# Cross-attention and LoRA feed-forward layer: the product with v for four heads at once, key-block sums of the denominators off TensorE, key projections in whole float32, new orders

**Trace summary.** One profiled execution on the slowest core, in us unless ns is written; L12 is line 12 of the kernel. 1 busy time (PEld: TensorE's weight loads), 2 busy tenths in 40 slices (PEclk: granted clock), 3 DMA queues, 4 the chain that ended last, 5 costly groups with the idle time before them and its releaser, 6 DMA issues.

```text
span 134.2 us, 2954 instructions; the slowest of 8 cores (131.9 to 134.2 us)
## 1 busy us (share of the span) xinstructions
PE 124.1 (92%) x1190; PEld 102.4 (76%) x1190; DVE 96.4 (72%) x203; ACT 56.7 (42%) x84; POOL 46.0 (34%) x55
## 2 busy tenths in 40 slices
PE   5978999999999999999997998499999889999991
PEld 5967978687777766977597965256977889899990
DVE  0437791298998599899999699959997995360711
ACT  3135957736746634387517372163433011102400
POOL 3230389246310860401990069600035504200000
PEclk9999999999999999999999999779999999999998
DMA  3799999500000000000097000000000000110011
GB/s 110 174 243 340 343 324 250 195 5 0 2 5 0 0 0 5 2 0 5 7 264 181 5 0 0 0 5 0 0 0 7 0 0 0 39 44 0 0 39 39
DMA packets 3885, 8.83 MB, mean 66 GB/s; under 512 B 560, under 2 KB 1072, under 8 KB 3872
## 3 DMA queue, kind: packets, MB, share of 16 engines
q1 hardware_dynamic: 3872, 8.65, 21.6%
HBM read 8.13 MB, written 0.52 MB: 64 GB/s over the span
## 4 chain that ended last, share of the span: by engine, by line
PE 67%; DVE 28%; issue 2%; ACT 1%; POOL 0%; POOLq 0%; DVEq 0%
DVE den_sum L737 8%; PE o_ps L549 8%; PE s_ps L535 6%; DVE s_ps L729 6%; PE g_ps L628 6%; PE g_ps L482 4%; PE g_ps L495 4%; PE o_ps L453 4%; PE g_ps L490 4%; PE o_ps L554 3%; PE g_ps L604 3%; PE s_ps L604 3%; PE g_ps L632 3%; PE g_ps L505 3%; PE g_ps L512 2%; PE g_ps L508 2%
## 5 line engine op out<-in xcount | busy, mean ns | idle before, releaser
L729 DVE SCALAR_TENSOR_TENSOR s_ps<-s_ps,bound 128x1024 f32<-128x1024 f32 x16 | 19.4, 1226 | 7.0 <-PE s_ps L535 6.9
L369 POOL TENSOR_TENSOR oT_lo<-o_raw,oT_hi 128x512 fp32r<-128x512 f32 x7 | 9.0, 1287 | 29.5 <-ACT oT_hi L389 29.5
L423 ACT ACTIVATE exp_s<-s_ps 128x1024 f32<-128x1024 f32 x16 | 16.3, 1022 | 4.7 <-DVE s_ps L729 4.2
L549 PE MATMUL o_ps<-exp_s,v 128*32 128x256 f32 x256 | 18.0, 400 | 0.2 <-issue 0.2
L737 DVE TENSOR_TENSOR den_sum<-den_T 64x8 f32<-64x8 f32 x32 | 17.5, 547 | 0.8
L549 PEld LDWEIGHTS o_ps<-exp_s,v 128*32 128x32 f32 x256 | 6.9, 112 | 6.3 <-issue 2.4
L554 PE MATMUL o_ps<-exp_s,ones 128*32 128x256 f32 x128 | 10.2, 390 | 0.0
L389 ACT ACTIVATE oT_hi<-o_raw 128x512 fp32r<-128x512 f32 x8 | 5.0, 628 | 10.1 <-DVE o_raw L748 7.2
L389 ACT ACTIVATE qT_hi<-g_ps 128x512 fp32r<-128x512 f32 x8 | 4.8, 597 | 7.5 <-PE g_ps L495 7.5
L389 ACT ACTIVATE v<-g_ps 128x512 f32<-128x512 f32 x8 | 4.8, 598 | 7.1 <-PE g_ps L512 7.0
L640 DVE TENSOR_TENSOR kT_lo<-g_ps,kT_hi 128x512 fp32r<-128x512 f32 x8 | 5.5, 683 | 2.9 <-ACT kT_hi L389 2.8
(11 more groups left out here) (133 smaller groups left out, 313.9 us busy)
## 6 DMA issues: line engine op xcount, KB each, us to landing
wq_in<-in_Wq SPq DMA_DIRECT2D x4, 256.0 KB, 9.2
wk_in<-in_Wk SPq DMA_DIRECT2D x4, 256.0 KB, 8.5
wv_in<-in_Wv SPq DMA_DIRECT2D x2, 512.0 KB, 9.4
wi_in<-in_wi SPq DMA_DIRECT2D x2, 512.0 KB, 8.4
wf_in<-in_wf SPq DMA_DIRECT2D x2, 512.0 KB, 9.6
wo_in<-in_Wo SPq DMA_DIRECT2D x2, 512.0 KB, 13.6
c_in<-in_ctxT SPq DMA_DIRECT2D x2, 257.0 KB, 9.4
x_s<-in_x SPq DMA_DIRECT2D x2, 256.0 KB, 5.8
```

Source lines behind the costliest of these rows:

```text
L369: pool.tensor_tensor(oT[1][:, 2 * k:2 * k + 2, :], o_raw[:, slot:slot + 2, :], as_f32(oT[0][:, 2 * k:2 * k + 2, :]), ALU.subtract).then_in ...
L423: act.activation(exp_s[:, k % 2, :, :, :], s_ps[k % 2][:, :, :, :], ACT.Exp, scale=SCALE) \
L549: pe.matmul(o_ps[k % 2][rows, 0, :], v[:, j, 2 * k + h, 32 * d:32 * d + 32], exp_s[:, k % 2, h, j, :], start=j == 0, stop=False, skip_grou ...
L729: dve.scalar_tensor_tensor(s, s, -LIMIT, limit.to_broadcast([128, 2 * JC, T]), ALU.max, ALU.min).then_inc(clipped, 1)
```

**Timings so far.**

| | before |
|---|---|
| time, median of 3 runs | 137.11 us (136.07 to 139.09) |
| the profiled execution | 135.97 us, span of its slowest core 134.2 us |
| spans of the eight cores | 131.9 to 134.2 us |
| TensorE matmul busy | 124.1 us (92%), 1190 records |
| VectorE / ScalarE / GpSimd busy | 96.4 / 56.7 / 46.0 us |
| chain that ended last | TensorE 67%, VectorE 28% of the span |
| granted TensorE clock, 80 to 90 us, slowest core | 0.83 (1.00 in the other stretches up to 120 us) |

**Task.**

```python
# cross-attention
q = layernorm(x) @ Wq
k, v = split(context @ Wkv, 2)                 # 16 heads of 64
sim = einsum('bhid,bhjd->bhij', q, k) * 64**-0.5
sim = where(mask[:, None, None, :], sim, -max) # mask over keys
sim = clip(sim, -5.0, 5.0)
attn = softmax(sim)
out = einsum('bhij,bhjd->bhid', attn, v) ... @ Wo + bo
x = x + tanh(g_xattn) * out
# feed-forward, on h = layernorm(x)
top1 = argmax(h @ gate_W.T + gate_b)
inter = relu(h @ wi_W.T + wi_b + (h @ lora_A[top1].T) @ lora_B[top1].T)
x = x + tanh(g_ffn) * (inter @ wo_W.T + wo_b)
```

**Patch.**

- `apply` and `norm` go by four heads, four an item, in one `o_ps` and one `den_ps` buffer where there were two `o_ps`. The product writes both 32-column halves of four heads.
- The exps of the two key blocks are added ahead of the denominator matmul, by VectorE (7 of 16 pairs) or GpSimd (9 of 16), as steps `sum b.p`. `norm` has no addition any more. exp and sum buffers hold four pairs.
- Steps `k 0.0` and `k 0.1` multiply unrounded float32 weights and context directly. Item 1 still takes the high and low parts of wk and of the context.
- The warm-up matmuls go from 11 to 2; the 6 of `fill` stay. wk's first piece is loaded second, after x.
- All five orders are new, and some low-part subtractions change engines. Wo's rows are ordered on the host to match.

```diff
 TENSOR_ORDER = (
-    "fill 0.6, xT 0.0, q 0.0, k 0.0, q 0.1, scores 0.0, scores 0.1, k 0.1, v 0.0, v 0.1, k 0.2, v 0.2, "
-    "apply 0.0, scores 0.2, scores 0.3, v 0.3, q 0.2, apply 0.1, k 0.3, xT 1.0, apply 0.2, scores 0.4, "
...
+    "fill 0.6, xT 0.0, k 0.0, q 0.0, q 0.1, k 0.1, scores 0.0, scores 0.1, v 0.0, v 0.1, q 0.2, k 0.2, "
+    "scores 0.2, scores 0.3, apply 0.0, q 0.3, k 0.3, scores 0.4, scores 0.5, apply 0.1, v 0.2, v 0.3, xT 1.0, "
+    "scores 0.6, scores 0.7, q 1.0, k 1.0, apply 0.2, q 1.1, k 1.1, scores 1.0, scores 1.1, v 1.0, v 1.1, "
+    "q 1.2, k 1.2, scores 1.2, scores 1.3, apply 0.3, k 1.3, scores 1.4, scores 1.5, wo 0.0, wo 0.1, apply 1.0, "
+    "q 1.3, v 1.2, apply 1.1, x2T 0.0, v 1.3, scores 1.6, scores 1.7, apply 1.2, gate 0.0, up 0.0, wo 1.0, "
+    "downT 0.0, apply 1.3, add_lora 0.0, wo 1.1, up 0.1, add_lora 0.1, up 0.2, add_lora 0.2, wo_end 1.0, "
...
 SYNC_ORDER = (
-    "x 0.0, w:wq 0.0, ctx 0.0, row 0.0, w:wk 0.1, w:wk 0.0, w:wq 0.1, w:wv 0.0, w:wk 0.2, x 1.0, w:wv 0.1, "
+    "x 0.0, w:wk 0.0, ctx 0.0, w:wq 0.0, w:wq 0.1, w:wk 0.1, w:wv 0.0, w:wk 0.2, x 1.0, ctx 1.0, w:wq 0.2, "
...
-WHOLE_STEPS = []
+WHOLE_STEPS = [("k", 0, 0), ("k", 0, 1)]
...
-    WARM_UP = 11
+    WARM_UP = 2
...
-        exp_s = sb("exp_s", [128, 2, 2, JC, T])
+        exp_s = sb("exp_s", [128, 4, 2, JC, T])
+
+        exp_sum = sb("exp_sum", [128, 4, 2, T])
...
-        o_ps = [ctx.enter_context(nc.psum_tensor(f"o_ps{i}", [128, 2, T], F32)) for i in range(2)]
+        o_ps = ctx.enter_context(nc.psum_tensor("o_ps", [128, 2, T], F32))
+        den_ps = ctx.enter_context(nc.psum_tensor("den_ps", [128, T], F32))
...
+        def sum_of(p):
+
+            return exp_sum[:, p % 4, :, :], exp_s[:, p % 4, :, 0, :], exp_s[:, p % 4, :, 1, :]
...
+                elif what == "sum":
+                    wait(pool, exp_done, b, k)
+                    wait(pool, pv_mm, b, k // 2 - 2)
+                    pool.tensor_tensor(*sum_of(k), ALU.add).then_inc(gpsimd_sum, 1)
...
                 elif what == "apply":
-                    wait(pe, v_hi, b, 1 + 2 * (k // 4))
-                    wait(pe, o_normed, b, k - 2)
+
+
+                    wait(pe, v_hi, b, 1 + 2 * (k // 2))
+                    wait(pe, o_normed, b, k - 1)
+                    wait(pe, exp_done, b, 2 * k + 1)
                     if b == 0 and k == 0:
                         pe.wait_ge(ones_set, 1)
-                    wait(pe, exp_done, b, k)
-                    for j in range(JC):
-                        for d in range(2):
-                            for h in range(2):
-                                rows = slice(64 * d + 32 * h, 64 * d + 32 * h + 32)
-                                pe.matmul(o_ps[k % 2][rows, 0, :], v[:, j, 2 * k + h, 32 * d:32 * d + 32],
-                                          exp_s[:, k % 2, h, j, :], start=j == 0, stop=False, skip_group_check=True)
-                    for j in range(JC):
-                        for h in range(2):
-                            rows = slice(64 * j + 32 * h, 64 * j + 32 * h + 32)
-                            last = pe.matmul(o_ps[k % 2][rows, 1, :], ones[:, :], exp_s[:, k % 2, h, j, :],
-                                             start=False, stop=True, skip_group_check=True)
+                    heads = [(n, slice(32 * n, 32 * n + 32), (2 * k + n // 2) % 4, n % 2) for n in range(4)]
+                    for half in range(2):
+                        for j in range(JC):
+                            for n, rows, slot, h in heads:
+                                pe.matmul(o_ps[rows, half, :], v[:, j, 4 * k + n, 32 * half:32 * half + 32],
+                                          exp_s[:, slot, h, j, :], start=half + j == 0, stop=j == JC - 1,
+                                          skip_group_check=True)
+                    for pair in range(2):
+                        wait_sum(pe, b, 2 * k + pair)
+                    for n, rows, slot, h in heads:
+                        last = pe.matmul(den_ps[rows, :], ones[:, :], exp_sum[:, slot, h, :], start=True, stop=True,
+                                         skip_group_check=True)
                     last.then_inc(pv_mm, 1)
...
+                elif what == "sum":
+                    wait(dve, exp_done, b, k)
+                    wait(dve, pv_mm, b, k // 2 - 2)
+                    dve.tensor_tensor(*sum_of(k), ALU.add).then_inc(vector_sum, 1)
                 elif what == "norm":
 
                     wait(dve, pv_mm, b, k)
-                    dve.transpose(den_T[:, :], o_ps[k % 2][:, 1, :]).then_inc(den_turned, 1)
+                    dve.transpose(den_T[:, :], den_ps[:, :]).then_inc(den_turned, 1)
                     wait(dve, den_turned, b, k)
-                    for blocks in range(2):
-                        last = dve.tensor_tensor(den_sum[64 * blocks:64 * blocks + 64, :], den_T[0:64, 0:T:32],
-                                                 den_T[64:128, 0:T:32], ALU.add)
-                    last.then_inc(den_added, 1)
-                    wait(dve, den_added, b, k)
-                    dve.reciprocal(den_inv[:, :], den_sum[:, :]).then_inc(inverted, 1)
+                    dve.reciprocal(den_inv[:, :], den_T[:, 0:T:32]).then_inc(inverted, 1)
...
-                    if b * NU + k // 2 >= 2:
-                        wait_o_lo(dve, *divmod(b * NU + k // 2 - 2, NU))
-                    dve.tensor_tensor(o_raw[:, k % 4, :], o_ps[k % 2][:, 0, :], inverse[:, :], ALU.mult) \
-                        .then_inc(o_normed, 1)
+                    if b * NU + k >= 2:
+                        wait_o_lo(dve, *divmod(b * NU + k - 2, NU))
+                    slot = 2 * (k % 2)
+                    dve.tensor_tensor(o_raw[:, slot:slot + 2, :], o_ps[:, :, :],
+                                      inverse[:, None, :].to_broadcast([128, 2, T]), ALU.mult).then_inc(o_normed, 1)
```

More of the change, by code:

```diff
@@ L88, in gated_cross_attention_and_lora_ffn @@
     WHOLE = WHOLE_STEPS
+    VECTOR_SUMS = [(b, p) for what, b, p in VECTOR if what == "sum"]
+    GPSIMD_SUMS = [(b, p) for what, b, p in GPSIMD if what == "sum"]
     VECTOR_O = [(b, u) for what, b, u in VECTOR if what == "o"]
@@ L155, in gated_cross_attention_and_lora_ffn @@
         inverse = sb("inverse", [128, T])
-        den_sum = sb("den_sum", [128, T // 32])
         den_inv = sb("den_inv", [128, T // 32])
@@ L183, in gated_cross_attention_and_lora_ffn @@
         xT_mm, x2T_mm = event("xT_mm", 1), event("x2T_mm", 1)
-        s_mm, pv_mm = event("s_mm", NP), event("pv_mm", NP)
+        s_mm, pv_mm = event("s_mm", NP), event("pv_mm", NU)
         wo_mm, gate_mm, downT_mm = event("wo_mm", IT), event("gate_mm", 1), event("downT_mm", 1)
@@ L189, in gated_cross_attention_and_lora_ffn @@
         xT_hi, x2T_hi = event("xT_hi", 1), event("x2T_hi", 1)
-        exp_done, den_added = event("exp_done", NP), event("den_added", NP)
+        exp_done = event("exp_done", NP)
         o_hi, downT_ready, inter_hi = event("o_hi", NU), event("downT_ready", 1), event("inter_hi", 4)
@@ L197, in gated_cross_attention_and_lora_ffn @@
         clipped, den_turned, inverted, inv_spread, o_normed = (
-            event("clipped", NP), event("den_turned", NP), event("inverted", NP), event("inv_spread", NP),
-            event("o_normed", NP))
+            event("clipped", NP), event("den_turned", NU), event("inverted", NU), event("inv_spread", NU),
+            event("o_normed", NU))
         x2_ready = event("x2_ready", IT)
@@ L210, in sem_of @@
             return ctx.enter_context(nc.semaphore(name))
+        vector_sum, gpsimd_sum = sem_of("vector_sum"), sem_of("gpsimd_sum")
         vector_o_lo, gpsimd_o_lo = sem_of("vector_o_lo"), sem_of("gpsimd_o_lo")
@@ L236, in wait_whole_keys, with wait_sum @@
                 wait(eng, k_mm, b, max(users))
+        def wait_sum(eng, b, p):
+            if (b, p) in VECTOR_SUMS:
+                eng.wait_ge(vector_sum, VECTOR_SUMS.index((b, p)) + 1)
+            else:
+                eng.wait_ge(gpsimd_sum, GPSIMD_SUMS.index((b, p)) + 1)
+        def sum_of(p):
+            return exp_sum[:, p % 4, :, :], exp_s[:, p % 4, :, 0, :], exp_s[:, p % 4, :, 1, :]
         def wait_o_lo(eng, b, u):
@@ L417, in _ @@
                     wait(act, v_mm, b, k)
-                    wait(act, pv_mm, b - 1, 4 * half + 3)
+                    wait(act, pv_mm, b - 1, 2 * half + 1)
                     evac(v[:, j, 8 * half:8 * half + 8, :], src.rearrange("p (h d) -> p h d", d=DH), v_hi)
@@ L421, in _ @@
                     wait(act, clipped, b, k)
-                    wait(act, pv_mm, b, k - 2)
-                    act.activation(exp_s[:, k % 2, :, :, :], s_ps[k % 2][:, :, :, :], ACT.Exp, scale=SCALE) \
+                    wait(act, pv_mm, b, k // 2 - 2)
+                    act.activation(exp_s[:, k % 4, :, :, :], s_ps[k % 2][:, :, :, :], ACT.Exp, scale=SCALE) \
                         .then_inc(exp_done, 1)
                 elif what == "o":
-                    wait(act, o_normed, b, 2 * k + 1)
```

(8 more changed lines are left out.)

**Effect.** The kernel now needs 10.3% less time.

The changed kernel takes 0.8975 of the time of the kernel before (95% interval 0.8848 to 0.9102): 10.3% faster, 122.8 us where the kernel before took 136.8. The profiled execution took 123.23 us, with a span of 121.4 us on its slowest core (118.5 to 121.4 over the eight). In two of the four executions of the changed kernel two cores of one die had a granted clock of 0.83 and the time was 135.3 and 135.6 us; both times above are means without such slow executions.

What follows compares the result with a forecast made beforehand. TensorE was taken to bound the kernel, busy for 124.1 of 134.2 us. Terms: -3.4 (denominators) + 0.6 (whole keys) - 2.5 (VectorE's holes) - 1.5 (head) = -6.8 us, giving 130.3 us, range 127.3 to 133.8.

Steps and rivals of the forecast that it cites:

- the term for VectorE: Holes that VectorE's work tears into TensorE, with the slow stretch after: 2.5 us counted as saved, of about 4 us.
- VectorE's load: VectorE's busy time: additions of 17.5 us and half the transposes and reciprocals go, sums and splits come; 15 net off 96.
- hole and slow stretch: Second item's middle: TensorE idle 2.34 us, then 16 matmuls in 1.94 us instead of 1.07; about 4 us on slowest cores.
- a discount for new waits: New waits on GpSimd's sums (1.3 us each) and a single o_ps buffer may give some back, so 2.5 us counted.
- the row with 3.45 us: Profile row in the second item's middle: one L737 addition pair on VectorE took 3.45 us, TensorE then idle 2.34 us.
- The denominators: Denominator matmuls on TensorE: key blocks added elsewhere, four heads need 8 records instead of 16; 3.4 us saved.
- The head: Start of the kernel: keys loaded second, unrounded and unsplit, start near 7 to 8 us; 1.5 us saved, possible 3.
- this risk: At the kernel's start, the shorter warm-up may leave the first matmuls at half clock; hence 1.5 us counted, not 3.
- Whole keys: Two whole-float32 key projections replace twelve one-pass matmuls (1.4 us) by eight records of about 0.21 us each: 0.6 us dearer.
- The way to the other side: TensorE's new waits ahead of each apply open eight holes over 0.8 us and lower the clock: about 138 us; slower 0.03.

**Why the prediction was wrong in size.**

The forecast was 130.3 us, 5% faster; measured were 122.8 us, 10.3% faster. The direction and most of the mechanisms were right. The sum was too small, and the step that failed is the term for VectorE: 2.5 us for the holes that its work tears into TensorE, where 6.4 us were measured. A second term, for changes of tile shape, is missing from the sum.

**The main cause: the small additions on VectorE, worth about half of the gain.** In the kernel before each pair of heads had two additions of 64x8 elements on VectorE. With these left out of the old kernel, all else as it was, it took 0.9535 of its time: 6.4 us, of the 14.0 that the whole change gained. TensorE's idle time fell from 7.1 to 3.6 us, and the slow stretch of the slowest cores (granted clock 0.83, a group of 16 product matmuls in 1.94 us instead of 1.07) went. All eight cores had the largest hole; three had the slow stretch behind it and ended at 134.0 to 134.2 us, the five others at 131.9 to 133.0. The prediction had VectorE's load right: it estimated 15 us less busy time, and 96.4 became 81.6. What this is worth it had wrong. It put hole and slow stretch together at about 4 us and booked 2.5, for a hole of 2.34 us ahead of the transposition of x2 and the stretch behind it. It looked at the largest hole only, while two more behind the head, 0.9 and 0.7 us, hung on VectorE's list too, the first by way of ScalarE, and went with the additions. And it took a discount for new waits on the sums and on the single output buffer, which never came: behind the first 8 us the new kernel's slowest core has no idle time on TensorE at all.

**Why these additions were so dear.** They had 17.5 us of busy time for 32 instructions, 547 ns on average, but 0.17 us for one that met nothing: by these numbers about 12 us, an estimate, were standing still. The trace shows additions ending within 0.05 us of the end of GpSimd's subtraction that ran beside them, 1.12 and 2.33 us long in one norm. With GpSimd's six large subtractions left out, plain copies by ScalarE in their place, and the additions kept, the additions took 9.0 us, the hole shrank to 0.19 us, and the old kernel ran at 0.9659 of its time, 4.6 us less. So most of the 6.4 us was waiting for GpSimd. The prediction had the row with 3.45 us for one pair of additions before it, but read it as VectorE's work and not as a stall with a cause.

**The denominators: right, and 3.4 us as forecast.** The prediction took 64 records off TensorE by adding the two key blocks on other engines. With the denominators multiplied by key block on TensorE again, the new kernel's span grew by 2.8 us and TensorE's time for them from 4.4 to 7.8, 3.4 more, as 64 records of about 54 ns should. The added sums (5.0 us on VectorE, 11.6 on GpSimd) cost nothing that shows, since TensorE waits for neither engine behind the head.

**Not in the sum at all: changes of tile shape.** Each change between whole-array matmuls and 64-row or 32-column tiles costs TensorE 0.18 to 0.24 us: 0.57 us instead of 0.47 for the first four whole-array matmuls after a change, 0.56 for the last four ahead of one. The old order had 43 such changes, the new one 28. By these numbers that is 2.7 to 3.6 us. Core 1 of the old kernel without the additions and core 1 of the new one, both at full clock, compared group by group, leave 2.5 us once denominators, warm-up and keys are set apart; so 2 to 3 us is an estimate. The direct test, which added 15 changes to the new kernel, gave 3.6 us more of matmul time but also opened new holes. The page "TensorEngine Tiling (Array Packing)" of the Trainium skill, section "Key Properties", says that changing the tiling mode drains TensorE. By that rule, the trace agrees, with about 0.1 us lost on each side of a change.

**The head: forecast 1.5 us, came to nothing on the slowest core.** The step was that keys loaded early and multiplied unsplit let TensorE start sooner. They did let the first key projection start at 7.96 us. But with the short warm-up six of the eight cores ran it at about half speed, 3.0 to 3.6 us instead of 1.9, and the slowest core sets the time. The prediction named this risk. Two cores that ran at full speed there ended at 118.5 and 118.7 us, against 121.4; with 11 warm-up matmuls in the new kernel every core took 1.9 to 2.0 us, and the four cores with full clock throughout ended at 118.5 to 119.9.

**Whole keys: forecast 0.6 us dearer, right at full speed, 2 at half speed.** Two key projections of twelve one-pass matmuls each became two of eight whole-float32 records each. The two took 3.0 us from start to start before, 3.4 and 3.9 on the two fast cores of the new kernel and 5.0 on its slowest.

**The way to the other side did not come.** New holes at each apply were the strongest way to a slower kernel. There are none, but the danger was real for a kernel of this kind: with VectorE's old work for normalising put back beside the new sums, the new kernel took 1.0689 of the old time, about 22 us more than without it, with TensorE's busy share at 85%.

In sum, by spans of the slowest core, 134.2 to 121.4 us, 12.8 less: 6.8 for the additions (127.4 without them), 3.4 for the denominators, 2 to 3 for the changes of shape, and near nothing for head, warm-up and keys together. The pieces were measured in different kernels, so that they add up is an estimate. The measured times differ by 14.0; the 1.2 us beyond the spans of the two profiled executions are left open.

**What to carry to other kernels.**

When one engine is busy for over 90% and the chain still runs through another for a quarter of the span, add up all the bound engine's waits that hang on the other's list, not the largest alone, and add the stretch at a lower clock behind them. Where instructions of one shape last three times as long on average as the shortest of them, as here 547 and 166 ns, suspect a wait inside them: lay the neighbour engine's timeline beside the group before pricing it. Where TensorE is full, the order of its list has a price of its own: keep steps of the same tile shape together.

**What the runs showed of the hardware.**

- Two-input additions of VectorE in SBUF, 0.17 us alone, took up to 2.37 us beside a GpSimd subtraction, and ended with it to within 0.05 us.
- A change of tile shape cost 0.18 to 0.24 us of TensorE's time, about half on each side of it.
- After 16 warm-up records, 1.1 to 1.8 us of idle time and four transposition records, some cores ran whole-array matmuls at the lower of TensorE's two levels (1.2 GHz) and some at the higher (2.4 GHz) in the same execution: 3.62 and 1.89 us for the same eight records. The granted clock of the stretch reads 1.00 in both cases, so there the level is read from the durations. With 34 warm-up records and no idle time between them and the transpositions all eight cores were at full speed.
